# A ConvNeXt-like block with routed experts: SyncE reuses twelve row numbers, and images 12 and 13 leave from another buffer

## What was changed

SyncE keeps the twelve registers `at` of the first round and no longer reads them a second time ahead of the loads of pairs 8 to 11. Group 6 (images 12 and 13) writes its sum into `ob_last`, a part of the tile `rows` that holds the fetched rows, and stores from there. Its first add no longer waits for the store of group 5 but for its own group's second `sum_rows`, since `ob_last` lies on rows that this sum reads. Its store counts on another semaphore.

```diff
+        ob_last = rows[:, :, :, :, :].rearrange("p k t c n -> p (k t c n)")[:, MAIN_ROWS:MAIN_ROWS + GROUP * MAIN_ROWS]
...
             def store(m):
                 sp.wait_ge(o_done, m * 3 + 3)
-                sp.dma_start(ov[:, bass.ds(m * GROUP, GROUP), 0:MAIN_ROWS], ob).then_inc(stored, 16)
+                sp.dma_start(ov[:, bass.ds(m * GROUP, GROUP), 0:MAIN_ROWS],
+                             ob_last.rearrange("p (i n) -> p i n", i=GROUP) if isinstance(m, int) and m == GROUPS - 2 else ob
+                             ).then_inc(last_stored if isinstance(m, int) and m == GROUPS - 2 else stored, 16)
...
             sp.wait_ge(pad_done, 16 * EXPERTS)
             sp.wait_ge(spare_done, 16)
-            at = load_table(mybir.EngineType.SP, 0, 0, False)
             for u in range(EARLY, SLOTS):
                 load(u, 0, u, False, at)
...
-            sp.wait_ge(stored, 16 * (GROUPS - 1))
-            sp.wait_ge(last_stored, 16 * 4)
+            sp.wait_ge(stored, 16 * (GROUPS - 2))
+            sp.wait_ge(last_stored, 16 * 5)
...
             def add_chunk(m, c, loop):
+                own = not loop and m == GROUPS - 2
                 dve.wait_ge(yT_done, m * 3 + (c + 1))
-                if c == 0 and (loop or m >= 1):
+                if own and c == 0:
+                    dve.wait_ge(ysum_done, m * 2 + 2)
+                if c == 0 and (loop or m >= 1) and not own:
                     dve.wait_ge(stored, m * 16)
...
+                if own:
+                    to = ob_last[:, c * 512:(c + 1) * 512]
                 if c == 1:
...
+                    to = of_two(to) if own else cells(to)
```

More of the change, by code:

```diff
@@ L998, in _ @@
             QUARTER, SKIP = MAIN_ROWS // 3, PIXELS - 2 * MAIN_ROWS // 3
+            of_two = lambda ap: ap.rearrange("p (i n) -> p i n", i=GROUP)
             def add_chunk(m, c, loop):
+                own = not loop and m == GROUPS - 2
                 dve.wait_ge(yT_done, m * 3 + (c + 1))
-                if c == 0 and (loop or m >= 1):
+                if own and c == 0:
+                    dve.wait_ge(ysum_done, m * 2 + 2)
+                if c == 0 and (loop or m >= 1) and not own:
                     dve.wait_ge(stored, m * 16)
@@ L1009, in add_chunk @@
                 to, of = oflat[:, at:at + n], groupP
+                if own:
+                    to = ob_last[:, c * 512:(c + 1) * 512]
                 if c == 1:
                     cells = lambda ap: ap.rearrange("p (i n) -> p i n", i=GROUP)[:, :, 0:QUARTER]
-                    here, to, of = cells(here), cells(to), of.rearrange("p (i n) -> p i n", i=GROUP)
+                    here, of = cells(here), of.rearrange("p (i n) -> p i n", i=GROUP)
+                    to = of_two(to) if own else cells(to)
                 v.tensor_tensor(to, of, here, ALU.add).then_inc(o_done, 1)
```

## The program it belongs to

```python
# x: (16, 128, 28, 28) f32
x = x + conv_block(layernorm_over_channels(x))      # depthwise 3x3, batch norm, relu, prune, 1x1, batch norm, relu, prune
t = to_tokens(x)                                    # 16 * 784 tokens of 128 values
n = layernorm(t)
top_vals, top_idx = top_k(n @ wg, 2)                # 16 experts, each token goes to two
w = softmax(top_vals)
for e in range(16):                                 # HIDDEN = 256
    h = silu(n @ w0[e]) * (n @ w1[e])
    out += weight_of(e) * (h @ wo[e])
x = from_tokens(t + out)
```

## The kernel as it stood

| | us |
|---|---|
| median of 3 runs (602.23 to 603.25) | 602.3 |
| profiled execution, own time | 605.33 |
| its span in the profile | 603.5 |
| TensorE matmul busy | 552.3 (92%) |
| VectorE busy | 480.4 (80%) |
| GpSimd busy | 423.7 (70%) |
| ScalarE busy | 379.1 (63%) |

### One profiled run, no edit

How to read it: one execution, slowest core, us unless ns; L and a number is a source line. 1 busy time by engine, 2 the same in 40 slices (tenths; PEclk the granted TensorE clock), 3 DMA queues, 4 the chain that set the end, 5 groups by cost and what they waited for, 6 DMA issues and landing times.

```text
span 603.5 us, 14225 instructions
## 1 busy us (share of the span) xinstructions
PE 552.3 (92%) x4113; PEld 470.9 (78%) x4114; DVE 480.4 (80%) x1725; ACT 379.1 (63%) x1047; POOL 423.7 (70%) x443
## 2 busy tenths in 40 slices
PE   8899998989898988767979999999999999999993
PEld 6556555555555555557979999999999999999992
DVE  4589999999999999967657777778787878787784
ACT  3266666666666665441757777777777777777761
POOL 4006777777777777777777777777777777777774
PEclk8999999999999998889999999999999999999998
DMA  6799111111111111111964433363737474655576
GB/s 162 206 310 342 57 49 55 53 49 53 52 49 53 49 53 53 50 54 56 234 152 106 107 106 105 102 212 107 245 112 241 120 229 124 192 165 162 170 276 201
DMA packets 50935, 79.60 MB, mean 132 GB/s; under 512 B 13424, under 2 KB 34928, under 8 KB 50768
## 3 DMA queue, kind: packets, MB, share of 16 engines
q1 hardware_dynamic: 34192, 50.33, 28.7%
q0 software_dynamic: 13504, 27.88, 13.8%
q10 hardware_dynamic: 3200, 0.92, 0.6%
HBM read 40.69 MB, written 38.41 MB: 131 GB/s over the span
## 4 chain that ended last, share of the span: by engine, by line
PE 56%; DVE 27%; issue 8%; ACT 3%; DMA 2%; DVEq 1%; POOL 1%; SPq 1%; POOLq 0%
PE pair L1253 26%; PE pair L1263 16%; DVE acc_x L740 7%; PE pair L1134 4%; PE pair L1246 4%; ACT h L555 3%; DVE mk L757 3%; PE pair L1125 3%; DVE idx L787 2%; DVE mk L747 2%; DVE xpad L724 2%; DVE top L783 1%; PE pair L1226 1%; DVE acc_x L764 1%; DMA sent<-rest_rows,rest_slot 1%
## 5 line engine op out<-in xcount | busy, mean ns | idle before, releaser
L490 POOL DMA_INDIRECT sent<-rows,slot x192 | 190.4, 991 | 98.1 <-issue 54.6
L506 POOL DMA_INDIRECT result<-yb,acc_x x154 | 152.3, 989 | 50.6 <-issue 43.4
L1253 PE MATMUL pair<-xT_hi,wup_hi 128*128 128x256 f32 x452 | 136.7, 302 | 0.0
L1047 DVE TENSOR_TENSOR acc_x<-xpad,pair 128x512 f32<-128x512 f32 x113 | 77.6, 686 | 64.6 <-ACT xpad L659 64.4
L1253 PE MATMUL pair<-xT_hi,wup_lo 128*128 128x256 f32 x452 | 127.7, 282 | 0.0
L1253 PE MATMUL pair<-xT_lo,wup_hi 128*128 128x256 f32 x452 | 127.6, 282 | 0.0
L1125 PE MATMUL pair<-xpad,tap_diag 128*128 128x392 f32 x320 | 115.1, 507 | 11.2 <-DVE xpad L724 11.2
L1263 PE MATMUL pair<-wo_sb,acc_x 128*128 x904 | 119.0, 274 | 0.1
L1263 PEld LDWEIGHTS pair<-wo_sb,acc_x 128*128 128x128 f32 x904 | 110.3, 191 | 0.3 <-issue 0.3
L1040 DVE TENSOR_TENSOR wup_lo<-w,wup_hi 128x128 fp32r<-128x128 f32 x452 | 102.0, 287 | 4.1 <-ACT wup_hi L643 3.7
L1125 PEld LDWEIGHTS pair<-xpad,tap_diag 128*128 128x128 f32 x320 | 59.1, 192 | 57.9 <-DVE xpad L724 20.2
(11 more groups left out here) (195 smaller groups left out, 824.4 us busy)
## 6 DMA issues: line engine op xcount, KB each, us to landing
rows<-result SPq DMA_DIRECT2D x14, 768.0 KB
acc_x<-sent SPq DMA_DIRECT2D x77, 130.0 KB
xres<-in_x SPq DMA_DIRECT2D x16, 392.0 KB, 3.8
padrow<-sent SPq DMA_DIRECT2D x36, 130.0 KB, 2.1
out_x<-h SPq DMA_DIRECT2D x6, 768.0 KB
w<-in_L_ffn_w SPq DMA_DIRECT2D x2, 2048.0 KB, 12.2
sent<-rows,slot POOLq DMA_INDIRECT x192
result<-yb,acc_x POOLq DMA_INDIRECT x154
```

The lines of the kernel that those rows point to most:

```text
L490: g.indirect_dma_start(out=sent, out_offset=bass.IndirectOffsetOnAxis(ap=to[:, t, c:c + 1], axis=0), in_=from_[:, t, c, :], in_offset=None ...
L506: g.indirect_dma_start(out=result, out_offset=bass.IndirectOffsetOnAxis(ap=xd[v][:, h, P + 1:P + 2].bitcast(I32), axis=0), in_=yb[v][:, h, ...
L1047: v.tensor_tensor(hh[:, (u - 1) % 2, :], sg[:, (u - 1) % 2, :], upP[(u - 1) % 2][:, 1, :], ALU.mult).then_inc(h_done, 1)
L1253: ins = t_.matmul(upP[k][:, c // 2, c % 2 * PAIR:(c % 2 + 1) * PAIR], wp[:, k, chunk], xp[:, k, :, :].rearrange("p h n -> p (h n)"), start ...
```

## On the chip

New time over old: 0.9965, so close to no change.

The kernel after takes 601.95 us in the median of 21 runs (600.84 to 604.41), the kernel before 603.62 us in 21 runs beside it (601.89 to 608.24). The ratio is 0.9965, 95% interval 0.9949 to 0.998: 0.35% faster, which is 2.1 us of 603.62, with 1.2 to 3.1 us as the interval. The ratios in this document are those on record and not quotients of two medians, which lie 1.67 us apart here. The profiled execution after took 601.73 us, with a span of 600.0 us.

The account below looks back on a forecast made before the run. The prediction took TensorE's stall before pair 8, ended by SyncE's line of waits, as what the change shortens, with GpSimd still waiting for TensorE: 602.3 - 0.8 + 0.1 to 0 = 601.5 to 601.6 us; predicted 601.5, range 600.6 to 602.6.

Parts of the forecast that it names:

- The step that failed: At group 6's first add: removing its wait for group 5's store gains nothing here, perhaps a few tenths of a us elsewhere.
- the likeliest case: Whole kernel's time: a change within 0.2% either way, given chance 0.66.
- the given range: Whole kernel's time after the change: 600.6 to 602.6 us around the predicted 601.5 us.
- The registers: At SyncE's load for pair 8: without the second reading, load and pair 8 come some 0.8 us sooner.
- That GpSimd would not swallow it: In later rounds GpSimd still waits for TensorE, so the 0.8 us passes to the end within a few tenths.
- The new wait: At group 6's first add: waiting for VectorE's own sum may add about 0.1 us, where GpSimd is later anyway.
- The way to the other side: Second stage: gapless GpSimd queues earlier pair 8, new wait delays last transposes; 602.5 us; slower by over 0.2% had chance 0.07.

Follow-up runs that it names:

- one of them in effect the same program: Kernel before with the row-number table read three times ahead of pairs 8 to 11, which became one read; 602.78 us, ratio 0.9996 to the kernel before.

## Looking back

### Why the prediction was right in direction and too small

**The main cause** is the wait that group 6's first add had on group 5's store in the shared buffer. Without this wait alone, the second reading of the row numbers still in place, the kernel was 0.29% faster (interval 0.04 to 0.55%). With only the reading removed it was 0.15% faster, within noise (0.13% slower to 0.44% faster); these intervals overlap, so the times alone do not rank the two halves. What shows the wait are the longest executions and the traces. Over 605 us took 20 of 79 runs of the kernel before, 9 of 36 runs of three kernels close to it that keep the wait (one of them in effect the same program), and none of 45 runs of three kernels without it. Put back alone into the kernel after, the wait held VectorE for 3.06 us, and the last scatter came 2.96 us later. With the store issued one pair later, the kernel with the shared buffer took 606.00 us and the one with a buffer of its own 601.42 us. In both traces of the program before the wait was free. That a late store is what made its longest executions long is inferred from these kernels one line away, and what makes the store land late stays open.

**The step that failed** is the price of that wait. The prediction read off one trace that the store had landed within 4.7 us of its issue (the trace's completions say 4.3 us), and said that the wait "cost nothing in this execution; in others it may have cost a few tenths". Where traces one line away show it, it cost 3 to 5 us: VectorE stood 4.85 us for it with only the reading removed, 3.06 us with the wait put back. The 0.29% that the buffer gave by itself are 1.75 us of 604.16 us, the median of before on that chip. So the sum came to 0.8 us where 2.1 us (1.2 to 3.1) was measured, and the likeliest case, a difference within 0.2%, was not the one that came. That 601.95 us lies in the given range is partly luck of the start: the kernel before took 603.62 us beside it and not the 602.3 us, a median of three runs, that the sum started from.

**The registers** were sized about rightly. The prediction gave 0.80 us for reading twelve row numbers on the line that ends TensorE's stall, passed on to pair 8. With the reading it took 0.75 to 0.80 us in four traces, and from the last landing to pair 8's start 3.13 to 3.33 us; in three traces without it 2.47 to 2.60 us, so 0.5 to 0.9 us less. What landed last in the trace before was not the padding, as the prediction has it, but the scatter of the leftover tokens 0.2 us later; the price is the same. In the time of the whole kernel it is not resolved: with only the reading removed the ratio was 0.9985, interval 0.9956 to 1.0013.

**That GpSimd would not swallow it**, as it still waits for TensorE in later rounds, is borne out in part. GpSimd's first scatter of results was 0.91 us earlier after the change (300.47 for 301.38), pair 8 was 3.01 us earlier and the last scatter 3.08 us: the end followed TensorE and not GpSimd's own start. In a second trace of the program before, pair 8 came 0.81 us and the last scatter 0.84 us later than after the change. But when, in the kernel after with group 5's store one pair later, pair 8 started another 1.57 us earlier, at 305.13, the last scatter came only 0.22 us earlier. So the passing on had a limit there, and in an execution where the transfers ahead of pair 8 land early the reading may cost little; no run tested that.

**The new wait**, for VectorE's own second sum, was given up to 0.1 us and no effect. The add starts 0.10 us after the sum's end in place of 0.08 us before it, and TensorE's wait for it grew from 0.27 to 0.47 us. The next scatters keep the spacing that they had (590.67 to 592.70 before, 587.59 to 589.61 after), so nothing of it is seen at the end.

**The way to the other side**, GpSimd busy without a gap and the new wait delaying the last transposes, did not come: the kernel got faster. Of its first half, the 0.22 us just told is a sign; of its second none was seen.

One profiled execution of each kernel would have misled here as well. Their spans differ by 3.5 us, and none of that is the main cause: about 1.2 us is an earlier issue of the padding and another 1.2 us a quicker landing of what pair 8 waits for, both from one execution to the next, about 0.7 us is the reading, and some 0.4 us lies behind the last scatter.

### What to carry to other kernels

A wait with no idle time in one trace is not a free wait: look at what it waits for, and how much that varies. Here one store took 4.3 to 9.5 us to land. Such a wait is best given several microseconds of slack, or taken off the path with a second buffer when a dead one (one whose contents nobody needs any more) is at hand. And where runs of a kernel spread by more than 1%, count the long tail of each variant beside the median: here the tails pointed to the wait where the ratios did not tell the halves of the change apart.

### What the runs showed of the hardware

One store of 768 KB took from 3.5 us (group 6's, after the change) to 9.54 us (group 5's, with only the second reading removed) to land, in programs that differ by a few lines. Group 5's store landed after 4.3 and 4.4 us in the two traces in which SyncE issued the fetch of the last image about 1 us behind it, after 6.4 to 7.7 us in the three with the fetch from 0.4 us ahead to just behind it, and after 9.3 and 9.5 us in the two with the fetch 0.75 us ahead; with the fetch 2.6 us ahead it took 5.8 us. The Trainium skill's page "SBUF — State Buffer", section "The DMA setup-cost knee", gives about 2 us and the bytes at 436 GB/s for a transfer; for 786,432 bytes that is an estimate of 3.8 us, which the 3.5 us and 4.3 us come near and the 6.4 to 9.54 us don't. The Trainium skill's page "DMA: Bandwidth & Descriptors", section "Issuing engines are not separate DMA queues", says that transfers started by ScalarE, SyncE or GpSimd run on the same 16 DMA engines and interleave; the landings of 9.3 and 9.5 us with SyncE's fetch 0.75 us ahead of ScalarE's store fit that, but no run was made to test it.

Reading twelve registers out of one small table in SBUF held SyncE for 0.75 to 0.80 us ahead of pair 8 in the four traces that have this reading; the first reading of the same twelve numbers, ahead of the first pairs, took 0.96 to 0.97 us in all eight. From the last landing to the issue of pair 8's load it was 0.93 to 0.99 us with the reading and 0.15 to 0.32 us without it.
